# Writing softmax exponentials in runs of 32, with V's rows in the matching order and new instruction orders

## The edit

The scores of a query tile stand in PSUM by key; inside a block of 128 keys the old code reads key 4k+c as (k, c) and writes it to piece c, place k. The new code reads key 32c+k as (c, k) and writes it to piece c, place k. After the transposes and the DMAs partition 4k+c holds key 32c+k, so the copy of V ahead of its transpose takes its columns in that order. The scaling of the output goes through the same elements in another order. The lists of all engines and of the DMA queue are new.

```diff
 def copy_vT(banks, g, half, nxt):
...
-    nc.scalar.copy(rope_a[:, n % 2, HALF:2 * HALF], ps_s[:, banks["P", n][0], BANK:2 * BANK]).then_inc(vT_copied, 1)
+    to = rope_a[:, n % 2, HALF:2 * HALF].rearrange("d (i k c) -> d i k c", i=KT, c=QUADS)
+    src = ps_s[:, banks["P", n][0], BANK:2 * BANK].rearrange("d (i c k) -> d i k c", i=KT, c=QUADS)
+    nc.scalar.copy(to, src).then_inc(vT_copied, 1)
 def exponentials(banks, g, u, nxt):
...
-    to = prob_unit(u).rearrange("p (c h j k) -> p h j k c", c=QUADS, h=heads, k=QUAD)
+    to = prob_unit(u).rearrange("p (c h j k) -> p h j c k", c=QUADS, h=heads, k=QUAD)
     for i in range(heads):
...
-        src = ps_s[:, s, at:at + (t + 1) * P].rearrange("p (j k c) -> p j k c", c=QUADS, k=QUAD)
+        src = ps_s[:, s, at:at + (t + 1) * P].rearrange("p (j c k) -> p j c k", c=QUADS, k=QUAD)
         nc.scalar.activation(to[:, i], src, ACT.Exp, bias=neg_max[:, c:c + 1],
                              accum_out=row_sum[:, c:c + 1]).then_inc(exp_done, 1)
 def scale_out(g, t, nxt):
...
-    src = ps_o[:, t % OUT_BANKS, :].rearrange("p (a h q) -> p h a q", a=QUADS, h=REP)
-    inv = inv_b[:, t % INV_BUFS, :].rearrange("p (a q h) -> p h a q", a=QUADS, h=REP)
-    nc.vector.tensor_tensor(o_sb[:, :].rearrange("p (h a q) -> p h a q", a=QUADS, h=REP), src, inv,
-                            ALU.mult).then_inc(o_scaled, 1)
+    to = o_sb[:, :].rearrange("p (h a q) -> p a h q", a=QUADS, h=REP)
+    src = ps_o[:, t % OUT_BANKS, :].rearrange("p (a h q) -> p a h q", a=QUADS, h=REP)
+    inv = inv_b[:, t % INV_BUFS, :].rearrange("p (a q h) -> p a h q", a=QUADS, h=REP)
+    nc.vector.tensor_tensor(to, src, inv, ALU.mult).then_inc(o_scaled, 1)
 ("TensorE", "body"): """
-    S7 P5 O1 O2 U1 W0 O3 S8 S9 O4 S10 S11 O5 W1 O6 S12 S13 W2 S14 O7 O8 O9 S15 S16 S17 O10 O11 W3 O12
-    O13 O14 S18 S19 P0' O15 O16 S20 S21 O17 S22 O18 O19 O20 S23 P1' O21 W4 O22 O23 O24 P2' O25 O26 O27
-    P3' O28 S0' U0' O29 O30 O31 W5 S1' S2' O32 S3' P4' O33 O34 O35 W6 S4' S5' O0' W7 S6'""",
+    O0 S6 U1 S7 O1 O2 S8 S9 W0 O3 O4 O5 S10 S11 S12 W1 S13 O6 S14 O7 O8 W2 O9 S15 S16 S17 O10 O11 W3 S18
+    O12 O13 O14 S19 P0' S20 O15 O16 O17 P1' S21 O18 O19 O20 W4 S22 O21 S23 O22 O23 O24 P2' O25 O26 O27
+    P3' O28 O29 W5 O30 O31 U0' P4' O32 S0' S1' O33 O34 O35 W6 S2' S3' S4' W7 S5' P5'""",
 ("DMA", "body"): """
-    L2 L3 I1 D5 J1 K0' K1' I2 I3 D6 D7 J2 K2' D8 D9 D10 D11 J3 K3' I4 D12 D13 D14 D15 D16 J4 I5 D17 D18
-    J5 D19 L0' D20 L1' I6 D21 J6 D22 D23 D0' I7 I0' J7 D1' J0' D2' D3' D4'""",
+    I1 D4 D5 I2 J1 K0' J2 K1' D6 D7 D8 D9 I3 D10 D11 K2' J3 K3' I4 D12 D13 D14 J4 D15 L0' D16 D17 D18
+    L1' I5 I6 J5 D19 D20 D21 D22 D23 J6 I7 J7 D0' I0' D1' J0' D2' D3' L2' L3'""",
...
```

## What the kernel has to compute

```python
# x: 1024 tokens x 512; 32 query heads, 8 KV heads, head size 128; float32
def attn(x, wq, wk, wv, wo):
    xq, xk, xv = rope(heads(x @ wq)), rope(heads(x @ wk)), heads(x @ wv)
    keys, values = repeat(xk, 4), repeat(xv, 4)       # 4 query heads share one KV head
    scores = einsum('bhqd,bhkd->bhqk', xq, keys) / sqrt(128) + causal_mask
    return einsum('bhqk,bhkd->bhqd', softmax(scores), values).reshape(...) @ wo

def ffn(x, weight, bias):                             # 512 x 512 weight
    w_q = fp4_quant_per_group(weight)                 # groups of 128
    x_q = fp4_quant_per_token(clip(x, -3, 3))
    return einsum('bsi,oi->bso', x_q, w_q) + bias

x = x + layernorm(attn(layernorm(x), wq, wk, wv, wo))
x = x + layernorm(ffn(layernorm(x), weight, bias))
```

## Baseline

| | before |
|---|---|
| median time | 1081.81 us |
| profiled execution | 1084.87 us, its span 1083.1 us |
| TensorE matmuls busy | 966.8 us (89%) |
| VectorE busy | 801.8 us (74%) |
| GpSimd busy | 741.3 us (68%) |
| ScalarE busy | 643.2 us (59%) |
| exponentials, ScalarE | 325.0 us in 256, mean 1318 ns |
| mean granted TensorE clock | 0.969 of full speed |

### Its profile

How to read it: one execution, slowest core, us unless ns; L and a number is a source line. 1 busy time by engine, 2 the same in 40 slices (tenths; PEclk the granted TensorE clock), 3 DMA queues, 4 the chain that set the end, 5 groups by cost and what they waited for, 6 DMA issues and landing times.

```text
span 1083.1 us, 16532 instructions
## 1 busy us (share of the span) xinstructions
PE 966.8 (89%) x4528; PEld 760.1 (70%) x4528; DVE 801.8 (74%) x1022; ACT 643.2 (59%) x1053; POOL 741.3 (68%) x574
## 2 busy tenths in 40 slices
PE   3898899999999999899999999999999998766773
PEld 2777678777877777777877787777777776544553
DVE  6777576868677776777686858776777768979885
ACT  3257664777467755776477746775677646546332
POOL 5446676876866685867687686768586766556765
PEclk9989999999999999999999999999999999989897
DMA  5036551555146542665156514653366517333201
GB/s 189 1 84 159 140 145 37 139 160 150 44 114 171 138 96 64 169 153 138 40 143 161 142 44 120 169 144 86 74 166 154 129 45 205 107 87 83 58 20 59
DMA packets 152521, 122.52 MB, mean 113 GB/s; under 512 B 33584, under 2 KB 132144, under 8 KB 152496
## 3 DMA queue, kind: packets, MB, share of 16 engines
q1 hardware_dynamic: 152496, 122.23, 43.9%
HBM read 44.43 MB, written 2.23 MB: 43 GB/s over the span
## 4 chain that ended last, share of the span: by engine, by line
POOL 38%; issue 33%; DVE 11%; PE 11%; DMA 3%; SPq 2%; ACT 2%; POOLq 1%; DVEq 0%; ACTq 0%
POOL pT L862 22%; POOL rope_a L857 6%; POOL oT_lo L867 4%; POOL wqkv_lo L846 3%; PE ps_s L575 3%; PE ps_r L632 2%; POOL wo_lo L850 2%; DVE rounded L1054 2%; SPq L470 1%; DVE prob L1014 1%; DVE neg_max L1010 1%; DVE stats L935 1%; PE ps_s L661 1%; PE ps_s L600 1%; DMA pT<-prob 1%
## 5 line engine op out<-in xcount | busy, mean ns | idle before, releaser
L862 POOL TENSOR_TENSOR pT<-pT,pT_hi 128x512 fp32r<-128x512 f32 x288 | 389.0, 1373 | 179.6 <-ACT pT_hi L764 178.6
L754 ACT ACTIVATE prob<-ps_s,neg_max 128x128 f32<-128x128 f32 (+7 forms) x256 | 325.0, 1318 | 102.1 <-DVE neg_max L1010 84.0
L764 ACT CAST pT_hi<-pT 128x512 fp32r<-128x512 f32 x288 | 171.9, 619 | 149.9 <-PE ps_o L619 119.2
L1014 DVE STREAM_TRANSPOSE prob<-prob 128x768 f32<-128x768 f32 (+4 forms) x192 | 184.4, 969 | 67.6 <-ACT prob L754 67.0
L1010 DVE TENSOR_REDUCE neg_max<-ps_s 128x2 f32<-128x256 f32 (+5 forms) x192 | 177.8, 942 | 37.4 <-PE ps_s L604 36.7
L600 PE MATMUL ps_s<-kT_hi,qT_hi 128*128 128x512 f32 (+3 forms) x384 | 145.7, 379 | 24.3 <-ACT prob L754 19.7
L617 PE MATMUL ps_o<-pT_hi,v_hi 128*128 128x512 f32 x288 | 126.1, 438 | 28.9 <-DVE o_sb L1029 19.3
L867 POOL TENSOR_TENSOR oT_lo<-o_sb,oT_hi 128x512 fp32r<-128x512 f32 x64 | 90.3, 1411 | 79.3 <-ACT oT_hi L770 79.3
L602 PE MATMUL ps_s<-kT_hi,qT_lo 128*128 128x512 f32 (+3 forms) x384 | 134.3, 350 | 0.0
L601 PE MATMUL ps_s<-kT_lo,qT_hi 128*128 128x512 f32 (+3 forms) x384 | 134.3, 350 | 0.0
L575 PE MATMUL ps_s<-xT_hi,wqkv_hi 128*128 128x512 f32 x384 | 124.6, 406 | 0.0
(11 more groups left out here) (95 smaller groups left out, 1627.5 us busy)
## 6 DMA issues: line engine op xcount, KB each, us to landing
pT<-prob SPq DMA_DIRECT2D x192, 128.0 KB, 2.7
pT<-prob SPq DMA_DIRECT2D x192, 96.0 KB, 2.4
inv_b<-inverses SPq DMA_DIRECT2D x64, 256.0 KB, 3.6
pT<-prob SPq DMA_DIRECT2D x128, 112.0 KB, 2.5
pT<-prob SPq DMA_DIRECT2D x128, 80.0 KB, 2.2
stage<-in_L_attn_wq_dram SPq DMA_DIRECT2D x32, 256.0 KB, 3.0
stage<-in_L_attn_wo_dram SPq DMA_DIRECT2D x64, 128.0 KB, 2.6
pT<-prob SPq DMA_DIRECT2D x64, 64.0 KB, 2.1
```

The costliest lines, as they stand in the source:

```text
L754: nc.scalar.activation(to[:, i], src, ACT.Exp, bias=neg_max[:, c:c + 1], accum_out=row_sum[:, c:c + 1]).then_inc(exp_done, 1)
L764: nc.scalar.copy(by_quad(pT_hi[:, b % HI_BUFS, :]), pT_block(b).bitcast(F32)).then_inc(pT_hi_done, 1)
L862: nc.gpsimd.tensor_tensor(block, block.bitcast(F32), by_quad(pT_hi[:, b % HI_BUFS, :]).bitcast(F32), ALU.subtract).then_inc(pT_lo_done, 1)
L1014: nc.vector.transpose(prob_unit(u), prob_unit(u)).then_inc(prob_turned, 1)
```

## Forecast, written ahead of the run

TensorE was taken to bound the repeated step per KV head, so only its gaps could be saved: 2 to 2.5 us a step, 16 to 20 over eight steps, little elsewhere, giving 1064 us, between 1048 and 1078.

## Timing with the edit

The edit hardly moved the run time (+0.5%).

The changed kernel takes 1087.16 us against 1081.92 us in the same comparison: a ratio of 1.005 (95% interval 1.0031 to 1.007), slower by half a per cent. The profiled execution of the change has a span of 1088.4 us, against 1083.1 us before.

What follows compares the result with a forecast made beforehand.

Steps and rivals of the forecast that it cites:

- the price of a scattered write: ScalarE's exponentials: in runs of 32, 1024 columns fall from 2136 ns to about 1.25 us, all exponentials by some 150 us.
- only TensorE's gaps can be saved: Loop over KV heads: TensorE is busy 111.0 of 115 us, so faster ScalarE can only remove gaps, about 4 us.
- the exponentials come earlier, so reciprocals and probabilities follow earlier: Loop over KV heads: earlier exponentials shorten TensorE's later waits; with the new orders, 2 to 2.5 us a step back.
- The 16 to 20 us: Total gain over eight loop steps at 2 to 2.5 us each, out of TensorE's waits of 4 us a step.
- the lists: New orders in the loop: wo's last loads move a step forward, against TensorE's 6.1 us wait for wo's low half.
- The way to the other side: Reordered queues cost TensorE about 1 us more a step, or delay the feed-forward tail: about 1090 us; chance of slower 0.08.

## Looking back

### Why the prediction was wrong

**The main cause.** The forecast was 1064 us, the measured time 1087.16 us. The new instruction lists make the loop slower: alone, over the old layout, they took 1.0035 of the time before. In the whole change the decisive item is the place of one load: the reciprocals of the fourth query tile stand behind the weight loads of q, k and v on the one DMA queue. With only that load put ahead of those weight loads the kernel goes from 1.005 of the time before to 0.9968, and its loop of six steps from 712.2 to 704.7 us. The late load held the scaling of the output on VectorE (idle 4.6 to 5.3 us a step, against 2.5 to 3.1 with the load put ahead), that held TensorE for up to 2.1 us a step since there is one PSUM bank for the output, and 0.7 us more at the next output projection; in one step the granted clock then fell to 0.51. It is not the only loss that the lists bring: over the old layout they made the loop as long (712.9 us) with less wait for the scaled output (7.3 us in six steps for 13.1) and more for exponentials (10.1 for 7.3).

**Right: the price of a scattered write.** The forecast was about 1.25 us for 1024 columns and some 150 us less of exponentials; it measured 1113 ns and 137 us (325.0 to 187.9). The Trainium skill, "SBUF — State Buffer", section "Door 1: The DMA port swizzle", says that consecutive accesses inside one 16-byte line run at full rate and that each step to a new line costs; the trace agrees in kind, with 1.84 ns a column for single scattered elements and 0.83 ns for runs of 32.

**Right: only TensorE's gaps can be saved.** The prediction said that a faster ScalarE can only remove TensorE's gaps, about 4 us in 115, since TensorE was busy 111.0 of 115 us. With the new layout alone, under the old lists, ScalarE gave back about 14 us in 115 and the whole kernel became 1.9 us, or 0.28%, faster (1082.43 for 1084.32 us).

**Wrong: "the exponentials come earlier, so reciprocals and probabilities follow earlier".** This was the step that failed; with the lists it was to give back 2 to 2.5 us a step, 16 to 20 us in all. TensorE's wait for the scaled output was 11.8 us in six steps; with the new layout alone it was still 10.3, and in the whole change 13.1. A reciprocal goes to DRAM and back, through two items on the DMA queue, and the queue issues in the order of its list. That the place in the list sets this wait shows in a further run: with the new layout under the old lists and the load of the third tile's reciprocals two placings earlier, the wait fell from 10.3 to 0.9 us. (The kernel got slower by it, 1.0132 of the time before: the queue then stood 14.3 us for 3.7 waiting for reciprocals to land, and TensorE waited 20.7 us for 3.1 for the probabilities placed behind them.) With the layout alone the wait for exponentials themselves (4.4 us) went, waits for probabilities grew from 1.4 to 3.1 us, and the six steps won 1.7 us. The 16 to 20 us came from a sum of waits that share a table but not a cause.

**Wrong in its net: the lists.** The forecast took from the lists only that wo's last loads come a step earlier. That held: 6.1 us of wait became none. But every other order was new as well, and new waits came up, 11.3 us together: for the split of k (4.9 us), for the output accumulator (3.5) and for exponentials (2.9 more).

**The way to the other side was near the truth, with too small a chance (0.08).** It had reordered queues make TensorE wait about 1 us more a step, or a delayed end, and 1090 us. Measured were (31.3 - 24.0) / 6 = 1.2 us more of wait a step, a loop longer by 10.5 / 6 = 1.75 us a step, and 1087.16 us. A delayed end does not show: in the one trace of each kernel, the start and the part behind the loop were 5.2 us shorter together.

**What stays open.** With the reciprocals' load put ahead of the weight loads, the six steps still take 704.7 us, 3.0 more than before and 4.7 more than the new layout under the old lists. The trace there shows waits for the split of k (5.5 us) and for exponentials (7.4). That VectorE's splits of q and k got longer, as the last section tells, probably has a part in it. So may the queue itself: in these six steps it stands 23.9 us waiting for reciprocals to land in DRAM, where the kernel before stood 3.6. No run isolates either. Where the gain outside the loop comes from was not tested.

### What to carry to other kernels

Addresses that let an engine write in runs pay at once on that engine, but the step gains only what its bounding engine waited for that very result: split a table of waits by what each one really hangs on before adding it up. On a queue that issues in order, a small load that one engine needs soon must not stand behind bulk loads that nobody needs yet, and not so far ahead that the queue blocks on its input: here one place too late cost 0.8%, and another load put too early cost 1.6%. When a retuned schedule comes with a data-path change, measure the four combinations: the two parts can have opposite signs, and need not add up (here 0.9972 and 1.0035 of the time before alone, 1.005 together).

### What the runs showed of the hardware

VectorE's splits of q and k grew without a change to them: the mean of q's went from 1615 to 2126 ns, of k's from 1087 to 1663 ns, with the new lists over the old layout too (1937 and 1728). The lists set this: the new layout under the old lists left them at 1615 and 1073 ns. One such split of q and GpSimd beside it, in the trace of the change:

```profile
626.67 3.33 DVE L1000 TENSOR_TENSOR qT_lo<-rope_a,qT_hi 128x1024 fp32r<-128x1024 f32 x1 [0.21 <-ACT qT_hi L741]
```

```profile
626.52 2.40 POOL L859 TENSOR_TENSOR rope_a<-rope_a,rope_b 128x1024 f32<-128x1024 f32 x1
628.86 2.30 POOL L869 TENSOR_TENSOR oT_lo<-o_sb,oT_hi 128x512 fp32r<-128x512 f32 x1
```

VectorE's split ends 1.1 us after GpSimd's sum has ended (630.00 less 628.92), about what the shortest such split takes in all (1.19 us), and GpSimd's next instruction takes 2.30 us where its mean is 1.44: they went one after the other. The Trainium skill, "SBUF — State Buffer", section "Who interferes with whom", says that a VectorE instruction with two SBUF inputs and a GpSimd instruction that reads SBUF exclude each other for the whole instruction; this trace agrees. It is a cost that a list's order sets, some (68.0 + 26.6 - 51.1 - 17.4) / 8 = 3.3 us of VectorE's time a step here.

The strided read of PSUM by ScalarE, one element in 32, took no longer than the contiguous one (583 and 587 ns for 512 columns), while the strided write into SBUF had more than doubled the price of a column.
